# Fills of the pipelined slot loop moved to the score bank and the transpose bank

## The chip, the cores and the metric

The kernel runs on one core of one Trainium2 chip. The metric is the device time of one execution in microseconds (us). The engines named below are TensorE (PE; its weight loads are PEld), VectorE (DVE), ScalarE (ACT), GpSimd (POOL) and SyncE (SP), which issues all DMA. Each engine runs its own instructions in the order in which they are written, and semaphores order the engines against each other.

## The reference, cut to what matters

```python
def attn_layer(x, Wqkv, qs, ksc, Wo):
    q, k, v = jnp.split(x @ Wqkv, 3, -1)            # 16 heads of 64
    q = l2norm(q) * qs;  k = l2norm(k) * ksc        # then rotary with scales
    out = local_attention(q, k, v)                  # windows of 32, keys of own and previous window
    return out.reshape(b, n, INNER) @ Wo

def ffn_layer(x, g, bln, W1, b1, W2, b2):
    xn = (x - mu) / jnp.sqrt(var + 1e-05) * g + bln
    a, gate = jnp.split(xn @ W1 + b1, 2, -1)        # 341 + 341 columns
    return a * jax.nn.gelu(gate, approximate=False) @ W2 + b2

for i in range(6):                                  # the stack; it runs twice
    x = attn_layer(shift_tokens(x), ...) + x
    x = ffn_layer(shift_tokens(x), ...) + x
# x = x + 0.5*stack(layernorm(x)); x = x + global_attention(layernorm(x)); x = x + 0.5*stack(layernorm(x))
```

The input is 2 x 1024 tokens of 128 numbers, that is 16 tiles of 128 tokens. The stack of six layers runs before and after one softmax attention over all 1024 tokens of a sequence.

## The kernel before

Every stack is one long software pipeline of **slots**. A slot m is one tile and one group of four heads; there are 6 layers x 16 tiles x 4 groups = 384 of them (SLOTS), run twice (h = 0 and 1). Each engine has a function slot(h, m) that issues what it does in slot m for several earlier slots: PE makes the queries and keys of slot m (three 512-column products, L506 to L508, into QK2[m % 2]), transposes the probabilities of slot m-14 (L539), the rotated queries and keys of slot m-8 (L548, into TPS_), makes the scores of slots m-11 and m-10 in every odd m (mask L600, two halves L580, into both banks of S2), attention times values of slot m-15 (L619) and the values of slot m-12 (L656, last in the slot). ACT takes the exponentials of the pair in the even slot (L748: four activations for each of the two banks), and copies QT, KT (L739, L740) and VR (L732) and squares (L757). DVE opens an even slot with two row maxima and BIAS (L885, L889), then has the rotary products (L910 to L912, which read QK2), the copy PT (L932), the sums of squares (L948), and RSUM (L981). POOL adds (L431), scales keys (L438) and normalises probabilities (L425).

Two kinds of **fills** run beside the pipeline. The *up products* are the first product of the feed-forward layer: for each block of four tiles (16 slots) six products of three matmuls each (L643 to L645), three for the gate (part 1), then gelu on ACT (L801 with its table load, and L802, the load that brings the usual table back), then three for the other half. The *joined weights* WVO (L566) are made in slots 10 to 13 of each layer of 64 slots, half of a group ahead of the values and half behind them. Where each step of a block falls is written out by hand in the tables USUAL, BLOCK_21, BLOCK_22 and BLOCK_23: block b has its step at slot 16 b + at. In this text "slot 14" means a slot with m % 16 = 14.

In the kernel before, both kinds of fill are written to the bank of QK2 that slot m does not use (`bank`, L551). So PE waits in bank_free() (L553) until DVE has read slot m-1's queries and keys out of it, and the next slot's first product waits (L504) until DVE has read the fill. DVE reads an up product at L963 or L967, in the middle of its slot, and the joined weights at L972, followed by a wait and a memset (L974) that raises fill_read.

The normalised input XN of a block's four tiles (POOL L419) is transposed one tile per slot in slots 7, 8, 11 and 12 of the block (PE L524, DVE L925), split into a high part (ACT L796, slot 13) and a low part (POOL L446, slot 14), and used by the up products from slot 15 on. The last product of the feed-forward layer (`down`, L534) is in slots 10, 14, 2 and 6.

Of the kernel before, what the change touches and what calls it, by code (L numbers as in the profile page):

```python
# [11 lines left out]
ALU = mybir.AluOpType  # L12
# [84 lines left out]
def xn_item(m):  # L97

    for i in range(CT):
        b = block_at(m, "xnT", i)  # L100
        if b is not None:
            return b, i
# [42 lines left out]
SEG, FILL = running(has_segment), running(has_fill)  # L145

# [16 lines left out]
def build(nc, x, wq, wk, wv, wqkv, wvt, qk_rows, qk_swap_rows, wo, ln_g, ln_b, w1, b1, w2,  # L163
          rope_cos, rope_sin, ident, masks, out):
    with ExitStack() as ctx:
# [97 lines left out]
        wvo_half = sem("wvo_half"); scores_half = sem("scores_half"); wvo_ready = sem("wvo_ready"); tab_ready = sem("tab_ready")  # L263
# [28 lines left out]
        def _(sp):  # L292
# [38 lines left out]
            def slot(h, m):  # L331
# [152 lines left out]
        def _(pe):  # L484
# [4 lines left out]
            def slot(h, m):  # L489
# [5 lines left out]
                if slot_active(n):  # L495
# [8 lines left out]
                    if m > FIRST and has_fill(h, m - 1):  # L504
                        pe.wait_ge(fill_read, FILL[h, m - 1])
# [4 lines left out]
                if has_segment(h, m):  # L510
# [40 lines left out]
                bank = QK2[:, (m + 1) % 2, :]  # L551

                def bank_free():  # L553
                    if slot_active(m - 1):
                        pe.wait_ge(rotprod_done, N(m - 1) + 1)
                    elif FILL[h, m] > 1:
                        pe.wait_ge(fill_read, FILL[h, m] - 1)
# [35 lines left out]
                if pair:  # L593
# [34 lines left out]
                if wi is not None:  # L628
                    bank_free()
                    if wi[1] == 0:  # L630
                        pe.wait_ge(wv_in, 32 * (h * LAYERS + wi[0] + 1))
                    joined(0).then_inc(wvo_half, 1)
                u = up_item(m)
                if u is not None:
                    bank_free()
# [11 lines left out]
                s = m - LAG_V  # L647
                if slot_active(s):
                    l, T, g = s // LAYER, s // GROUPS, s % GROUPS
                    if s >= 1:  # L650
                        pe.wait_ge(v_ready, N(s))
                    if s % LAYER < GROUPS:
                        pe.wait_ge(wvo_ready, GROUPS * (h * LAYERS + l) + g + 1)
                    for w in range(WINS):
                        for i in range(GH):
                            last = mm(VPS[i * WIN:(i + 1) * WIN, w * P:(w + 1) * P], XTF[:, T % XTF_RING, w * WIN:(w + 1) * WIN], WVO[:, i, g, :],  # L656
                                      start=True, stop=True, skip_group_check=True)
                    last.then_inc(v_done, 1)
# [61 lines left out]
        def _(act):  # L720
# [4 lines left out]
            def slot(h, m):  # L725
# [68 lines left out]
                if b is not None:  # L794
                    act.wait_ge(xnT_ready, CT * (h * HBLOCKS + b) + CT)
# [54 lines left out]
        def _(dve):  # L850
# [23 lines left out]
            def slot(h, m):  # L874
# [39 lines left out]
                if has_segment(h, m):  # L914
# [5 lines left out]
                    if xi is not None:  # L920
# [4 lines left out]
                        dve.tensor_scalar(XN[:, i, :], MISC, LNG[:, l:l + 1], LNB[:, l:l + 1], ALU.mult, ALU.add).then_inc(xnT_ready, 1)  # L925
# [29 lines left out]

                u = up_item(m)
                if u is not None:
                    b, k, part = u
                    l = b // CT
                    dve.wait_ge(fill_done, FILL[h, m])  # L960
                    made, bias = QK2[:, (m + 1) % 2, :], B1[:, k, l, part:part + 1]
                    if part:
                        dve.tensor_scalar(GS[:, k, :], made, bias, None, ALU.add).then_inc(fill_read, 1)  # L963
                    else:
                        B = h * HBLOCKS + b
                        dve.wait_ge(gelu_ready, B + 1)
                        dve.scalar_tensor_tensor(HT[:, B % 2, k, :], made, bias, GS[:, k, :], ALU.add, ALU.mult).then_inc(fill_read, 1)  # L967
                wi = wvo_item(m)
# [183 lines left out]
```

## Time and profile before

| what | us |
|---|---|
| median of 3 runs (3729.94 to 3732.82) | 3731.04 |
| the profiled execution, its own time | 3728.12 |
| its span | 3726.3 |
| PE busy | 3440.7 (92%) |
| DVE busy | 2920.8 (78%) |
| ACT busy | 2782.3 (75%) |
| POOL busy | 2371.4 (64%) |

The profile of one execution has busy times by engine, groups of instructions by source line, the chain that ended last, and every instruction in order of time. A matmul's end is modelled, so in the timeline the distance between the starts of two matmuls is what a step costs PE, not the printed duration. The two pipelines take from 29.2 to 1712.1 and from 1945.3 to 3626.4 us (first to last L506); between and behind them lie the emptying slots and the global attention.

### The profile page before, as it was taken

What the parts mean: (1) busy time and instruction counts of PE and PEld (TensorE: products, weight loads), DVE (VectorE), ACT (ScalarE), POOL (GpSimd) and SP (SyncE); (2) the same over time, 40 slices, a digit from 0 to 9 for tenths busy, and PEclk for the clock granted to TensorE, in tenths of its full rate; (3) what the DMA queues carried; (4) which work ended last, traced back from release to release, by engine and by line L of the source; (5) the groups of instructions that cost most, each with busy time, mean ns of one, the idle gap of its engine ahead of it and who ended that gap; (6) DMA issues with size and microseconds to landing.
All of it is one profiled execution on the core that took longest, in us unless ns stands there. A gap on an engine that the chain in (4) does not pass through costs nothing.

```text
span 3726.3 us, 175219 instructions
## 1 busy us (share of the span) xinstructions
PE 3440.7 (92%) x72227; PEld 2589.2 (69%) x72227; DVE 2920.8 (78%) x8497; ACT 2782.3 (75%) x10046; POOL 2371.4 (64%) x3082
## 2 busy tenths in 40 slices
PE   5999999999999999999768999999999999999997
PEld 4777776777777777776446777777777776777775
DVE  6887887887887888886457887887887887887884
ACT  3887887887887787787226887787887887887884
POOL 6775775675675676675006766766766765775662
PEclk9999999999999999999788999999999999999998
DMA  3001001000100100100001001001001001000000
GB/s 85 16 13 26 20 10 31 19 12 20 30 10 20 27 14 21 27 13 9 3 6 38 11 17 30 13 16 28 17 16 29 16 17 27 18 16 10 10 10 16
DMA packets 167544, 73.28 MB, mean 20 GB/s; under 512 B 117720, under 2 KB 164320, under 8 KB 166752
## 3 DMA queue, kind: packets, MB, share of 16 engines
q1 hardware_dynamic: 166752, 62.07, 6.8%
q8 instruction: 577, 9.45, 1.1%
q14 instruction: 215, 1.76, 0.2%
HBM read 35.81 MB, written 1.05 MB: 10 GB/s over the span
## 4 chain that ended last, share of the span: by engine, by line
PE 40%; ACT 26%; issue 13%; POOL 11%; DVE 10%; DMA 0%; SPq 0%; POOLq 0%; DVEq 0%; ACTq 0%
ACT PR L748 13%; PE b_v L656 8%; PE b_s L580 5%; PE b_out L619 5%; POOL QKR L431 4%; PE b_t L548 3%; PE b_qk L506 3%; ACT SQ L757 3%; PE b_qk L643 2%; PE b_s L600 2%; PE b_pt L534 2%; ACT GS L801 2%; ACT VR L732 2%; POOL QKR L438 2%; DVE b_s L885 2%
## 5 line engine op out<-in xcount | busy, mean ns | idle before, releaser
L748 ACT ACTIVATE PR<-b_s,BIAS,RN 128x64 f32<-128x64 f32 x3072 | 1214.6, 425 | 77.7 <-DVE BIAS L889 70.9
L431 POOL TENSOR_TENSOR QKR<-QKC,QKS 128x512 f32<-128x512 f32 x768 | 984.0, 1281 | 14.6 <-DVE QKS L912 12.3
L732 ACT ACTIVATE VR<-b_v 128x512 f32<-128x512 f32 x724 | 449.9, 621 | 561.6 <-PE b_v L656 561.6
L656 PE MATMUL b_v<-WVO,XTF 128*32 128x128 f32 x24576 | 832.8, 275 | 3.6 <-issue 2.0
L656 PEld LDWEIGHTS b_v<-WVO,XTF 128*32 128x32 f32 x24576 | 649.2, 110 | 127.8 <-issue 99.8
L425 POOL TENSOR_TENSOR PR<-PR,RSUM 128x256 f32<-128x256 f32 x768 | 473.1, 616 | 409.8 <-DVE RSUM L981 409.0
L748 ACT ACTIVATION_READ_ACCUMULATOR PR<-b_s,BIAS,RN 128x1 f32 x3072 | 694.5, 226 | 0.0
L910 DVE TENSOR_TENSOR QKC<-b_qk,TABC 128x512 f32<-128x512 f32 x768 | 527.4, 687 | 119.8 <-ACT SQ L757 61.6
L757 ACT ACTIVATE SQ<-b_qk 128x512 f32<-128x512 f32 x768 | 484.0, 630 | 75.4 <-PE b_qk L508 75.2
L442 POOL TENSOR_TENSOR XTL<-XTF,XTH 128x128 fp32r<-128x128 f32 x192 | 88.0, 458 | 686.3 <-ACT XTH L784 578.6
L948 DVE TENSOR_REDUCE SS<-SQ 128x8 f32<-128x512 f32 x768 | 519.0, 676 | 0.0
L619 PE MATMUL b_out<-VR,PT 128*32 128x128 f32 x12096 | 494.8, 279 | 0.0
L438 POOL TENSOR_TENSOR QKR<-QKR,RN 128x256 f32<-128x256 f32 x768 | 472.4, 615 | 0.0
L548 PE MATMUL b_t<-IDF,QKR 128*128 128x128 f32 x3072 | 463.9, 274 | 0.8 <-ACT KT L740 0.8
L506 PE MATMUL b_qk<-WQH,XTH 128*128 128x512 f32 x768 | 386.5, 503 | 78.0 <-DVE GRS L974 48.0
L885 DVE TENSOR_REDUCE b_s<-b_s 128x4 f32<-128x256 f32 x768 | 323.7, 422 | 86.9 <-PE b_s L580 82.7
L548 PEld LDWEIGHTS b_t<-IDF,QKR 128*128 128x128 f32 x3072 | 362.1, 141 | 3.7 <-issue 2.7
L619 PEld LDWEIGHTS b_out<-VR,PT 128*32 128x32 f32 x12096 | 288.6, 109 | 99.3 <-issue 64.3
L580 PE MATMUL b_s<-KT,QT 64*32 64x64 f32 x24576 | 349.6, 222 | 0.6 <-PE b_s L580 0.2
L580 PEld LDWEIGHTS b_s<-KT,QT 64*32 64x32 f32 x24576 | 225.3, 106 | 157.7 <-issue 156.3
L932 DVE COPY PT<-b_pt 128x256 f32<-128x256 f32 x768 | 318.8, 415 | 3.8 <-PE b_pt L539 3.1
L912 DVE TENSOR_TENSOR QKS<-b_qk,TABS 128x256 f32<-128x256 f32 x768 | 318.4, 415 | 0.0
(143 smaller groups left out, 6007.6 us busy)
## 6 DMA issues: line engine op xcount, KB each, us to landing
WQR<-wqkv SPq DMA_DIRECT2D x48, 256.0 KB, 3.1
XSA<-X SPq DMA_DIRECT2D x384, 32.0 KB
XSA<-X SPq DMA_DIRECT2D x384, 31.8 KB
WVT<-wvt SPq DMA_DIRECT2D x12, 512.0 KB, 4.6
WO<-wo SPq DMA_DIRECT2D x12, 512.0 KB, 5.7
XSA<-X SPq DMA_DIRECT2D x336, 0.2 KB
W<-w SPq DMA_DIRECT2D x12, 341.0 KB, 3.2
W<-w SPq DMA_DIRECT2D x12, 128.0 KB
```

The costliest lines, as they stand in the source:

```text
L431: pool.tensor_tensor(QKR[:, n % QKR_RING, :], QKC[:, n % 2, :], QKS[:, n % 2, :], ALU.add).then_inc(rot_added, 1)
L438: pool.tensor_tensor(kk, kk, RN[:, T % 4, g, GH:].unsqueeze(2).to_broadcast([P, GH, DH]), ALU.mult).then_inc(rot_ready, 1)
L506: mm(QK2[:, n % 2, :], XTH[:, T % 2, :], WQH[:, q % WQ_RING, :], start=True, stop=False)
L548: last = tr(TPS_[:, i * P:(i + 1) * P], QKR[:, s % QKR_RING, i * P:(i + 1) * P], IDF[:, :])
L580: return mm(S2[rows, s % 2, i * KEYS:(i + 1) * KEYS], QT[dims, s % 4, pr, rows], keys, start=False, stop=True, skip_group_check=True)
L619: last = mm(OUTP[rows, 0:P], PT[:, s % 2, blk, rows], VR[:, vt, g, vw * P:(vw + 1) * P], start=(g == 0 and blk == 0), stop=(g == GROUPS - ...
L656: last = mm(VPS[i * WIN:(i + 1) * WIN, w * P:(w + 1) * P], XTF[:, T % XTF_RING, w * WIN:(w + 1) * WIN], WVO[:, i, g, :], start=True, stop= ...
L732: A(VR[:, (s // GROUPS) % 2, s % GROUPS, :], VPS[:, :], ACT.Copy).then_inc(v_ready, 1)
L748: e = A(PR[:, s % 4, :, i, :], S2[:, s % 2, i * KEYS:(i + 1) * KEYS].rearrange("p (a b) -> p a b", a=2), ACT.Exp, bias=BIAS[:, s % 2, i:i ...
L757: A(SQ[:, n % 2, :], QK2[:, n % 2, :], ACT.Square).then_inc(squared, 1)
L910: dve.tensor_tensor(qc, raw, tab(TABC, 0, DH), ALU.mult)
L948: dve.tensor_reduce(SS[:, T % 2, g, :], SQ[:, n % 2, :].rearrange("p (h d) -> p h d", d=DH), AX.X, ALU.add).then_inc(summed, 1)
```

## The change

Both fills leave QK2. An up product goes to the score bank S2[m % 2] and is issued last in the slot, behind the values; PE waits for the exponentials that read this bank and for the last up product read from the same bank, and in the next slot the mask product of the scores waits for DVE's read. In the usual block up products stand in even slots alone, so they use the first score bank. The joined weights go to TPS_; PE waits for the copy of this slot's queries and keys, and the next slot's transposes wait for DVE's read. DVE reads fills at the end of its slot, behind L1014 (in the cut diff only the lines that change their text are shown, and the moved values of PE by their first and last lines); the wait and memset behind the copy of WVO are gone, and fill_read takes the place of wvo_ready. The waits of QK2 for fills are gone.

XN is transposed two tiles in one slot, into the second half of PTB, in slots 7 and 8 of a block, and split in slots 9 and 10 (41 and 42 of the table). Each pipeline has three slots fewer at its end.

```diff
-USUAL = dict(stats=(21, 25, 29, 33), rstd=(36,), newton=(37,), xn=(38, 38), xnT=(39, 40, 43, 44), xnh=(45,), xnl=(46,),
-             up=(47, 48, 49, 52, 53, 54), gelu=(50,), down=(58, 62, 66, 70))
+USUAL = dict(stats=(21, 25, 29, 33), rstd=(36,), newton=(37,), xn=(38, 38), xnT=(39, 40), xnh=(41,), xnl=(42,),
+             up=(46, 48, 50, 52, 54, 56), gelu=(50,), down=(58, 62, 66, 70))
 BLOCK_21 = dict(USUAL, down=(57, 58, 61, 62))
-BLOCK_22 = dict(USUAL, up=(47, 48, 49, 51, 52, 53), down=(55, 56, 57, 58))
-BLOCK_23 = dict(stats=(20, 24, 28, 32), rstd=(33,), newton=(33,), xn=(34, 34), xnT=(35, 36, 37, 38), xnh=(38,), xnl=(39,),
-                up=(39, 40, 41, 43, 44, 45), gelu=(42,), down=(46, 47, 48, 49))
+BLOCK_22 = dict(USUAL, up=(46, 47, 48, 49, 50, 51), gelu=(48,), down=(53, 54, 55, 56))
+BLOCK_23 = dict(stats=(20, 24, 28, 32), rstd=(33,), newton=(33,), xn=(33, 34), xnT=(34, 35), xnh=(35,), xnl=(35,),
+                up=(37, 38, 39, 40, 41, 42), gelu=(39,), down=(43, 44, 45, 46))
-FIRST, END = -4, SLOTS + 34
+FIRST, END = -4, SLOTS + 31
+def bank_read(h, m):
+    return max((FILL[h, k] for k in range(FIRST, m) if k % 2 == m % 2 and up_item(k) is not None), default=0)
...
@@ sync @@
-                    sp.wait_ge(wvo_ready, GROUPS * (L + 1))
+                    sp.wait_ge(fill_read, FILL[h, LAYER * l + WVO_AT + GROUPS - 1])
@@ tensor, slot @@
-                    if m > FIRST and has_fill(h, m - 1):
-                        pe.wait_ge(fill_read, FILL[h, m - 1])
                     mm(QK2[:, n % 2, :], XTH[:, T % 2, :], WQH[:, q % WQ_RING, :], start=True, stop=False)
...
-                        last = tr(MISC, XN[:, i, :], IDF[:, :])
+                        for k in range(2):
+                            last = tr(PTB[:, (2 + k) * P:(3 + k) * P], XN[:, i + k, :], IDF[:, :])
...
+                    if wvo_item(m - 1) is not None:
+                        pe.wait_ge(fill_read, FILL[h, m - 1])
                     for i in range(4):
                         last = tr(TPS_[:, i * P:(i + 1) * P], QKR[:, s % QKR_RING, i * P:(i + 1) * P], IDF[:, :])
...
-                        last = mm(bank[:, i * P:(i + 1) * P], WVT[dims, q, :], WO[dims, q, :], start=True, stop=True, skip_group_check=True)
+                        last = mm(TPS_[:, i * P:(i + 1) * P], WVT[dims, q, :], WO[dims, q, :], start=True, stop=True, skip_group_check=True)
...
+                    if up_item(m - 1) is not None:
+                        pe.wait_ge(fill_read, FILL[h, m - 1])
                     for b in range(2):
                         mm(S2[:, b, 0:GH * KEYS], IDB[:, :], MASK[:, kind, :], start=True, stop=False, skip_group_check=True)
...
-                    bank_free()
+                    if slot_active(m - LAG_T):
+                        pe.wait_ge(qkT_ready, N(m - LAG_T) + 1)
                     if wi[1] == 0:
...
+                s = m - LAG_V
+                if slot_active(s):
...
+                    last.then_inc(v_done, 1)
+
                 u = up_item(m)
                 if u is not None:
-                    bank_free()
+                    pe.wait_ge(exp_done, N(min(m - LAG_EXP, SLOTS - 1)) + 1)
+                    if bank_read(h, m):
+                        pe.wait_ge(fill_read, bank_read(h, m))
...
-                    mm(bank, wh, XNH[:, :], start=True, stop=False)
-                    mm(bank, wh, XNL[:, :], start=False, stop=False)
-                    mm(bank, wl, XNH[:, :], start=False, stop=True).then_inc(fill_done, 1)
+                    mm(S2[:, m % 2, :], wh, XNH[:, :], start=True, stop=False)
+                    mm(S2[:, m % 2, :], wh, XNL[:, :], start=False, stop=False)
+                    mm(S2[:, m % 2, :], wl, XNH[:, :], start=False, stop=True).then_inc(fill_done, 1)
@@ scalar, slot @@
-                    act.wait_ge(xnT_ready, CT * (h * HBLOCKS + b) + CT)
+                    act.wait_ge(xnT_ready, 2 * (h * HBLOCKS + b) + 2)
+                    if h or b:
+                        act.wait_ge(fill_done, fills(h * HBLOCKS + b - 1, 5))
                     A(XNH[:, :], XN[:, :, :].rearrange("p a b -> p (a b)"), ACT.Copy).then_inc(xn_high, 1)
@@ vector, slot @@
-                        dve.tensor_scalar(XN[:, i, :], MISC, LNG[:, l:l + 1], LNB[:, l:l + 1], ALU.mult, ALU.add).then_inc(xnT_ready, 1)
+                        for k in range(2):
+                            last = dve.tensor_scalar(XN[:, i + k, :], PTB[:, (2 + k) * P:(3 + k) * P], LNG[:, l:l + 1], LNB[:, l:l + 1], ALU.mult, ALU.add)
+                        last.then_inc(xnT_ready, 1)
...
-                    made, bias = QK2[:, (m + 1) % 2, :], B1[:, k, l, part:part + 1]
...
+                    made, bias = S2[:, m % 2, :], B1[:, k, l, part:part + 1]
-                    dve.tensor_copy(WVO[:, :, g, :], QK2[:, (m + 1) % 2, :].rearrange("p (i c) -> p i c", i=GH)).then_inc(wvo_ready, 1)
-                    dve.wait_ge(wvo_ready, GROUPS * (h * LAYERS + l) + g + 1)
-                    dve.memset(GRS[:, 0, 1:2], 0.0).then_inc(fill_read, 1)
+                    dve.tensor_copy(WVO[:, :, g, :], TPS_[:, :].rearrange("p (i c) -> p i c", i=GH)).then_inc(fill_read, 1)
```

## Rows read from the trace of the kernel before

**Rows 1.** L506 alone by stretch (length, PE, PEld, clock): block, four slots, four joined.

```profile
992.70:1062.30 69.60, 7.91 (x16) 2.98 (x16) 1.00 0.06 15
977.20:992.80 15.60, 2.01 (x4) 0.74 (x4) 1.00 0.12 29
898.20:923.20 25.00, 1.93 (x4) 0.74 (x4) 1.00 0.07 18
```

**Rows 2.** The same block, all engines: length, PE, PEld, DVE, ACT, POOL busy, clock.

```profile
992.70:1062.30 69.60, 67.02 (x1490) 50.88 (x1486) 58.96 (x168) 56.93 (x207) 52.25 (x68) 1.00 0.06 15
```

**Rows 3.** Timeline of PE, slot 1 of a block: start, us, engine, line, operation, [idle before].

```profile
1006.64 0.47 PE L506 MATMUL b_qk<-WQH,XTH 128*128 128x512 f32 x1 [0.30 <-DVE GS L963]
...
1007.41 0.27 PE L519 MATMUL b_pt<-IDF,XSA 128*128 128x128 f32 x1
1007.52 0.38 PE L539 MATMUL b_pt<-IDF,PR 128*128 128x128 f32 x2
...
1008.17 0.38 PE L600 MATMUL b_s<-MASK,IDB 128*128 128x256 bf16 x2
...
1009.83 0.51 PE L643 MATMUL b_qk<-XNH,W1H 128*128 128x512 f32 x1
1010.17 0.40 PE L644 MATMUL b_qk<-XNL,W1H 128*128 128x512 f32 x1
1010.40 0.39 PE L645 MATMUL b_qk<-XNH,W1L 128*128 128x512 f32 x1
1010.73 1.08 PE L656 MATMUL b_v<-WVO,XTF 128*32 128x128 f32 x32
1011.74 0.50 PE L506 MATMUL b_qk<-WQH,XTH 128*128 128x512 f32 x1
```

**Rows 4.** Timeline of PE, slots 8 and 9 of a block without up products.

```profile
969.58 0.50 PE L506 MATMUL b_qk<-WQH,XTH 128*128 128x512 f32 x1
...
972.67 0.50 PE L506 MATMUL b_qk<-WQH,XTH 128*128 128x512 f32 x1
...
974.59 0.38 PE L600 MATMUL b_s<-MASK,IDB 128*128 128x256 bf16 x2 [0.18 <-ACT PR L748]
...
977.25 0.51 PE L506 MATMUL b_qk<-WQH,XTH 128*128 128x512 f32 x1
```

**Rows 5.** Timeline of DVE behind an up product in slot 0.

```profile
1005.76 0.74 DVE L963 TENSOR_SCALAR GS<-b_qk,B 128x512 f32<-128x512 f32 x1
```

**Rows 6.** Timeline of ACT around the gelu, slots 3 to 5.

```profile
1016.69 0.65 ACT L732 ACTIVATE VR<-b_v 128x512 f32<-128x512 f32 x1
...
1022.14 0.40 ACT L748 ACTIVATE PR<-b_s,BIAS,RN 128x64 f32<-128x64 f32 x1
...
1024.69 0.44 ACT L748 ACTIVATE PR<-b_s,BIAS,RN 128x64 f32<-128x64 f32 x1
```

**Rows 7.** Timeline of PE, slot 10 with joined weights.

```profile
899.11 0.83 PE L534 MATMUL b_pt<-W,HT 128*128 128x128 f32 x6
899.78 0.38 PE L539 MATMUL b_pt<-IDF,PR 128*128 128x128 f32 x2
...
901.11 0.71 PE L566 MATMUL b_qk<-WO,WVT 64*128 64x128 f32 x4
901.74 1.08 PE L656 MATMUL b_v<-WVO,XTF 128*32 128x128 f32 x32
...
904.46 0.47 PE L506 MATMUL b_qk<-WQH,XTH 128*128 128x512 f32 x1 [1.00 <-DVE GRS L974]
```

**Rows 8.** Timeline of DVE, slots 11 and 12 with joined weights.

```profile
910.94 0.40 DVE L885 TENSOR_REDUCE b_s<-b_s 128x4 f32<-128x256 f32 x1
```

**Rows 9.** Timeline of ACT, slot 12 with joined weights.

```profile
911.57 0.41 ACT L748 ACTIVATE PR<-b_s,BIAS,RN 128x64 f32<-128x64 f32 x1 [1.54 <-DVE BIAS L889]
...
913.38 0.40 ACT L740 ACTIVATE KT<-b_t 128x256 f32<-128x256 f32 x1
```

**Rows 10.** Timeline of PE in the last block of the run.

```profile
3709.40 0.80 PE L643 MATMUL b_qk<-XNH,W1H 128*128 128x512 f32 x1 [0.84 <-DVE HT L967]
```

More of the change, by code:

```diff
@@ L97, in xn_item @@
 def xn_item(m):
-    for i in range(CT):
+    for i in range(CT // 2):
         b = block_at(m, "xnT", i)
         if b is not None:
-            return b, i
+            return b, 2 * i
 def down_item(m):
@@ L262, in build @@
         wq_high = sem("wq_high"); wq_ready = sem("wq_ready"); w1_high = sem("w1_high"); w1_ready = sem("w1_ready")
-        wvo_half = sem("wvo_half"); scores_half = sem("scores_half"); wvo_ready = sem("wvo_ready"); tab_ready = sem("tab_ready")
+        wvo_half = sem("wvo_half"); scores_half = sem("scores_half"); tab_ready = sem("tab_ready")
         xT_full = sem("xT_full"); xT_high = sem("xT_high"); xT_low = sem("xT_low")
@@ L549, in slot @@
                     last.then_inc(rotT_done, 1)
[L551 to L557, printed above, removed]
                 wi = wvo_item(m)
@@ L632, in slot @@
                     joined(0).then_inc(wvo_half, 1)
+                s = m - LAG_V
+                if slot_active(s):
+                    l, T, g = s // LAYER, s // GROUPS, s % GROUPS
+                    if s >= 1:
+                        pe.wait_ge(v_ready, N(s))
+                    if s % LAYER < GROUPS:
+                        pe.wait_ge(fill_read, FILL[h, LAYER * l + WVO_AT + g])
+                    for w in range(WINS):
+                        for i in range(GH):
+                            last = mm(VPS[i * WIN:(i + 1) * WIN, w * P:(w + 1) * P], XTF[:, T % XTF_RING, w * WIN:(w + 1) * WIN], WVO[:, i, g, :],
+                                      start=True, stop=True, skip_group_check=True)
+                    last.then_inc(v_done, 1)
                 u = up_item(m)
                 if u is not None:
-                    bank_free()
+                    pe.wait_ge(exp_done, N(min(m - LAG_EXP, SLOTS - 1)) + 1)
+                    if bank_read(h, m):
+                        pe.wait_ge(fill_read, bank_read(h, m))
                     b, k, part = u
@@ L642, in slot @@
                     wh, wl = [w[:, part, k * P:(k + 1) * P] for w in (W1H, W1L)]
-                    mm(bank, wh, XNH[:, :], start=True, stop=False)
-                    mm(bank, wh, XNL[:, :], start=False, stop=False)
-                    mm(bank, wl, XNH[:, :], start=False, stop=True).then_inc(fill_done, 1)
[L647 to L658, printed above, removed]
+                    mm(S2[:, m % 2, :], wh, XNH[:, :], start=True, stop=False)
+                    mm(S2[:, m % 2, :], wh, XNL[:, :], start=False, stop=False)
+                    mm(S2[:, m % 2, :], wl, XNH[:, :], start=False, stop=True).then_inc(fill_done, 1)
                 if wi is not None:
@@ L954, in slot @@
                     dve.tensor_scalar(SSC[:, T % 2, :, :], SS[:, T % 2, :, :], 1e-24, None, ALU.max).then_inc(rn_guard, 1)
[L956 to L960, printed above, removed]
-                    made, bias = QK2[:, (m + 1) % 2, :], B1[:, k, l, part:part + 1]
[L962 to L968, printed above, removed]
-                if wi is not None:
-                    l, g = wi
-                    dve.wait_ge(fill_done, FILL[h, m])
-                    dve.tensor_copy(WVO[:, :, g, :], QK2[:, (m + 1) % 2, :].rearrange("p (i c) -> p i c", i=GH)).then_inc(wvo_ready, 1)
-                    dve.wait_ge(wvo_ready, GROUPS * (h * LAYERS + l) + g + 1)
-                    dve.memset(GRS[:, 0, 1:2], 0.0).then_inc(fill_read, 1)
                 s = m - LAG_SUM
@@ L1014, in slot @@
                     dve.scalar_tensor_tensor(r, lv, 1.5, r, ALU.add, ALU.mult).then_inc(rstd_ready, 1)
+                u = up_item(m)
+                if u is not None:
+                    b, k, part = u
+                    l = b // CT
+                    dve.wait_ge(fill_done, FILL[h, m])
+                    made, bias = S2[:, m % 2, :], B1[:, k, l, part:part + 1]
+                    if part:
+                        dve.tensor_scalar(GS[:, k, :], made, bias, None, ALU.add).then_inc(fill_read, 1)
+                    else:
+                        B = h * HBLOCKS + b
+                        dve.wait_ge(gelu_ready, B + 1)
+                        dve.scalar_tensor_tensor(HT[:, B % 2, k, :], made, bias, GS[:, k, :], ALU.add, ALU.mult).then_inc(fill_read, 1)
+                wi = wvo_item(m)
+                if wi is not None:
+                    l, g = wi
+                    dve.wait_ge(fill_done, FILL[h, m])
+                    dve.tensor_copy(WVO[:, :, g, :], TPS_[:, :].rearrange("p (i c) -> p i c", i=GH)).then_inc(fill_read, 1)
                 d = down_item(m)
```

## The prediction

> **What bounds the kernel now.** I read the busy times by stretch first, to find a unit that repeats. It is a block of 16 slots, 69.6 us long [rows 1]; the clock granted there is 1.00, and PE is busy 67.0 us, DVE 59.0, ACT 56.9, POOL 52.3 [rows 2]. So PE is nearest to the bound. Then I read PE's timeline by the distances between starts, since the printed ends are modelled. That shows how much of the 69.6 us is PE's work and how much is waiting inside the slots.
>
> Slot 1 runs from 1006.64 to 1011.74, 5.10 us; the tile transpose L519 is 0.11 of it, the up product 0.90 (L643 1009.83 to L656 1010.73) [rows 3]. A bare odd slot is then 4.09. Slot 8 takes 3.09 with one tile transpose, so a bare even slot is 2.98 [rows 4]. A down product is 0.67 (L534 to L539) [rows 7]. A block is 8 x (2.98 + 4.09) + 8 x 0.11 + 4 x 0.67 = 60.1 us, and six up products of 0.90 make it 65.5. The block has 69.6, so PE waits 4.1 us in it.
>
> The waits are of three kinds. The first is QK2: the up product waits for the rotary products, and the next L506 for the fill's read, as the 0.30 in slot 1 [rows 3]. The second is the copy behind the joined weights: L506 idles 1.00 us in each of their slots [rows 7]. The third is ACT: in slot 9 the mask product starts 1.92 us into the slot (974.59), in slot 1 1.53, so it waited 0.39 [rows 3, 4]. Four slots with joined weights take 25.0 us against 15.6 without [rows 1], 9.4 us more, of which the work is 8 halves x 0.63 = 5.0 [rows 7].
>
> **Part 1: the up product behind the values, in even slots.** The waits for QK2 go. The price of the product itself also changes with its place. Its first distance is 0.34, the second 0.23, and the third, to the values, 0.33 [rows 3]. The neighbours there are products on 64x32 and 128x32 weights, its own are 128x128. In the new place it stands between the values and L506, whose weights are also 128x128, so there are two changes of shape fewer: 3 x 0.23, taken as 0.70. The bounds are 0.70 and 0.90, both from rows 3; I take 0.70, since a distance between equal shapes is what will stand there.
>
> The Trainium skill (TensorEngine Tiling (Array Packing), Key Properties) says that changing the tiling mode drains the engine. By that rule the two changes saved are worth about 0.1 us each and the time is the forecast's; without it each product still costs 0.90 and the time is that of the first rival. The 0.34 and 0.33 against 0.23 agree with the rule.
>
> New PE work of a block: 60.1 + 6 x 0.70 = 64.3 us. Then the waits that remain or arise.
>
> The mask in the next odd slot waits for DVE's read. The fill ends 0.1 us after PE has gone on (L645 starts at 1010.40 and takes 0.39, L656 starts at 1010.73 [rows 3]); the read is 0.74 [rows 5]. So it is over at about 0.9 us of the odd slot. The mask comes at 1.53, less 0.1 for the shape, so there are 0.5 us to spare: nothing. Behind the read on DVE are queued the rotary products, PT, the sums, RSUM and then the row maxima of the next pair, for which ACT waits. They start up to 0.9 us later than now. The ring from one mask to the next is scores (1.7), maxima to exponentials (910.94 to 911.57, 0.63 [rows 8, 9]), first to second bank (1022.14 to 1024.69, 2.55 [rows 6]), the second bank (1.8 with its release), about 6.7 to 6.9 us. Two slots with an up product last 7.07 + 0.70 = 7.8 at least. So maxima up to 0.9 late cost nothing.
>
> Slots 12 and 13 have no up product, and ACT bounds that pair: 7.67 us (969.58 to 977.25, the same pattern [rows 4]) against 7.18 of PE work, 0.5 wait. Slots 8 and 9 lose theirs, as slot 8 becomes longer.
>
> The gelu now waits for a read at the end of its own slot 2, but on ACT the second exponentials, VR, SQ and XTH stand before it, so it comes later than the read in any case. From VR of slot 3 to the exponentials of slot 4 ACT takes 5.45 us (1016.69 to 1022.14 [rows 6]). VR comes some 4.9 us after slot 2 begins (its row is 4.95 after 1011.74 [rows 3, 6]); slots 2 and 3 will last 4.35 + 4.1 = 8.45, so the exponentials start 1.9 us into slot 4. They read the bank until 1.9 + 1.8 = 3.7, and the up product could start at 2.98: a new wait of 0.7. The second bank is free 2.55 later, at 6.25; slot 4 is then 4.4 long, so the mask of slot 5 starts at 1.85 instead of 1.43: 0.4. Together 1.1 us.
>
> Sum: 64.3 + 0.5 + 1.1 = 65.9; 66.0 with 0.1 for POOL, whose low split XNL moves from slot 14 to slot 10, ahead of the weight splits there. Bounds for POOL are 0 and 0.5. A block gains 69.6 - 66.0 = **3.6 us**. 21 blocks of each pipeline have all six products in full slots: 42 x 3.6 = 151. Block 21, in the emptying slots, I take at 2: 4 in all.
>
> **Part 2: joined weights.** The copy is read at the end of its slot, and the next transposes wait for it at about 1.0 us of their slot: hidden. What is late next: the maxima open DVE's slot 12 behind the copy (0.1 + 0.7), exponentials start 0.63 later, KT starts 1.81 after these and takes 0.40 [rows 8, 9]: 3.65 us. The joined weights wait for KT and could start at 2.0 (2.98 less the values): 1.7 us of new wait. Slot 14 has the same delay and no joined weights, and its up product comes after it. Slot 10 has its maxima in time and waits 0.4. Odd slots copy KT before the second scores end: nothing. So four slots cost 5.0 + 1.7 + 0.4 more, less the 0.5 that the pair 12 and 13 waits anyway: 6.6 against 9.4, **2.8 us** a layer, 12 layers: 34. Bounds: 0.7 (the wait in slot 10 and in slot 14 as in slot 12) and 4.4 (none of these waits), so 8 and 53.
>
> **Part 3: two tiles at once, the split earlier.** The number of transposes and of DVE's operations is unchanged, and slots 7 and 8 have room. XNH waits for the last up product of the block before, one slot earlier. Nothing.
>
> **Part 4: the ends.** In the emptying slots an up product waits 0.84 us for the read of the one before [rows 10]; two banks now alternate. Some 20 such waits give 17 us. Against it, in block 22 the gelu comes a slot ahead of the reciprocal deviation of the last block; gelu and its two table loads are about 4 us of the 5.45 [rows 6], some 3.5 of them in the chain, 7 in two pipelines. Gain 10; bounds 0 and 20.
>
> **The sum.** 151 + 4 + 34 + 10 = 199. From the profiled execution's 3728.1: 3529; the median of the runs lies 2.9 above it, so **3532 us**.
>
> **The rivals.**
> 1. *The product costs 0.90 wherever it stands.* 288 x 0.2 = 58: 3590. Against it stand the distances in rows 3; for it, that no row shows an up product followed by L506 without a wait. 0.20.
> 2. *ACT binds every pair.* ACT's 56.9 us are 86% of 66.0. Should the 0.5 us of the pairs without products stay in the pairs with them (late maxima behind the read), this is 6 x 0.5 x 46 = 138: 3670. It decides once the maxima are over 0.9 us late. 0.10.
> 3. *Slower: the score bank is handed back late.* The mask, and with it all PE work of the odd slot, stands behind DVE's read, and DVE has 59.0 of 66.0 us to do. If DVE reaches the read 1.5 us after the product is done, 0.5 is covered and the mask waits 1.0: 288 us more, 3820. It makes the kernel slower from 0.7 us of wait per product. Against it: DVE's idle time, 10.6 us in the block, lies mostly at the ends of the slots, where the read comes. 0.06.
> 4. *Better:* ACT catches up in slots 4 and 12, and neither waits: 1.1 x 46 + 20 = 70 less, 3462. 0.05.
> 5. The freed waits turn up elsewhere and nothing moves: 3731. 0.03.
>
> The forecast itself, 3497 to 3567, has 0.56. The range 3490 to 3605 takes in the first rival too, 0.76, and with the bounds of parts 2 and 4 about 0.80. Faster by over 0.2% (7 us, about what a measurement can tell from no change) 0.91, within 0.03, slower 0.06.
>
> **What would show it.** Blocks of 66 us in the timeline of PE. L504's waits gone; three distances of 0.23 behind the values (0.34 at the first is a change of shape that stays). The read of a fill from 0.1 to 0.85 of the odd slot and the mask at 1.4 to 1.5. An up product that waits for ACT in slot 4 alone. Joined weights in slot 12 that wait for KT. I am wrong if masks wait for L963 or L967, or if the maxima start over 0.9 us behind the scores.

## The result, and the profile after

The changed kernel has a median of 3546.11 us (3540.83 to 3556.60, 4 runs) beside 3730.49 us for the kernel before on the same chip: a ratio of 0.9515 (95% interval 0.9498 to 0.9533). It is 184 us faster. The forecast was 3532 us, 199 less than before; the time lies 14 us above it and inside the range. The profiled execution took 3542.43 us, its span is 3540.6. One of the six executions of e9_filled_wait below took 5161 us at a granted clock of 0.57; it counts in the median given there (3544 us without it) and not in the ratio.

The page of the kernel after: busy time, share of the span and instructions of each engine, then the chain of work that ended last.

```profile
PE 3341.7 (94%) x72227; PEld 2618.5 (74%) x72227; DVE 2879.5 (81%) x8445; ACT 2769.6 (78%) x10046; POOL 2369.9 (67%) x3082
...
PE 68%; ACT 17%; POOL 6%; issue 5%; DVE 3%; DMA 0%; SPq 0%; POOLq 0%; DVEq 0%; ACTq 0%
```

PE's busy time fell by only 99 us, and its share rose from 92 to 94%. The chain runs through PE for 68% of the span; in the kernel before it was 40%.

The same stretches as in [rows 1], L509 alone (this is L506 of the kernel before): length, PE, PEld, clock. First a block, then slots 10 to 13 without joined weights, then with them.

```profile
949.15:1015.20 66.05, 7.38 (x16) 2.99 (x16) 1.00 0.06 15
933.65:949.15 15.50, 2.01 (x4) 0.74 (x4) 1.00 0.11 29
...
2683.50:2705.65 22.15, 2.00 (x4) 0.74 (x4) 1.00 0.08 21
```

The same block with all engines, as [rows 2]: length, PE, PEld, DVE, ACT, POOL busy, clock.

```profile
949.15:1015.20 66.05, 65.20 (x1494) 51.75 (x1490) 57.13 (x165) 56.59 (x207) 52.18 (x68) 1.00 0.06 15
```

A block takes 66.05 us where it took 69.6, and PE is busy in 65.2 of them. The four slots with joined weights take 22.15 where they took 25.0, but only in the layers in which the clock stays at 1.00; more on this below.

The timeline of PE, end of slot 0 and start of slot 1, as [rows 3].

```profile
1025.71 1.06 PE L643 MATMUL b_v<-WVO,XTF 128*32 128x128 f32 x30
1026.70 0.51 PE L659 MATMUL b_s<-XNH,W1H 128*128 128x512 f32 x1
1027.04 0.40 PE L660 MATMUL b_s<-XNL,W1H 128*128 128x512 f32 x1
1027.28 0.39 PE L661 MATMUL b_s<-XNH,W1L 128*128 128x512 f32 x1
1027.51 0.40 PE L509 MATMUL b_qk<-WQH,XTH 128*128 128x512 f32 x1
1027.74 0.40 PE L510 MATMUL b_qk<-WQL,XTH 128*128 128x512 f32 x1
...
1028.97 0.38 PE L600 MATMUL b_s<-MASK,IDB 128*128 128x256 bf16 x2
```

The timeline of DVE, the read of this product, as [rows 5].

```profile
1027.71 0.75 DVE L1010 TENSOR_SCALAR GS<-b_s,B 128x512 f32<-128x512 f32 x1 [0.51 <-PE b_s L661]
```

The up product stands behind the values with distances of 0.34, 0.24 and 0.23. The next slot's L509 follows without a wait, and its own distance to L510 is 0.23, where it is 0.34 in a slot that opens behind the values. The read lasts from 0.20 to 0.95 of the odd slot, and the mask comes at 1.46, with no idle time of PE in front of it.

### The profile page after: what moved, and what is told of

Read it like the earlier page. It is cut to its first block, busy times and chain, and to the rows that moved or that the text cites. A ratio compares the mean times of both kernels' runs of the same rounds, so it can differ in the third digit from the quotient of the medians.

```text
span 3540.6 us, 175222 instructions
## 1 busy us (share of the span) xinstructions
PE 3341.7 (94%) x72227; PEld 2618.5 (74%) x72227; DVE 2879.5 (81%) x8445; ACT 2769.6 (78%) x10046; POOL 2369.9 (67%) x3082
## 4 chain that ended last, share of the span: by engine, by line
PE 68%; ACT 17%; POOL 6%; issue 5%; DVE 3%; DMA 0%; SPq 0%; POOLq 0%; DVEq 0%; ACTq 0%
PE b_v L643 14%; PE b_out L619 8%; ACT PR L751 7%; PE b_s L578 7%; PE b_t L554 7%; PE b_qk L509 5%; PE b_qk L510 3%; PE b_qk L511 3%; PE b_pt L538 3%; PE b_pt L543 3%; PE b_s L659 3%; POOL QKR L436 3%; PE b_s L600 2%; ACT GS L806 2%; PE b_t L564 2%
## 5 line engine op out<-in xcount | busy, mean ns | idle before, releaser
L643 PEld LDWEIGHTS b_v<-WVO,XTF 128*32 128x32 f32 x24576 | 665.8, 110 | 46.8 <-issue 6.4
L619 PE MATMUL b_out<-VR,PT 128*32 128x128 f32 x12096 | 495.4, 279 | 0.0
L509 PE MATMUL b_qk<-WQH,XTH 128*128 128x512 f32 x768 | 363.9, 474 | 20.3 <-DVE QKS L917 9.8
L619 PEld LDWEIGHTS b_out<-VR,PT 128*32 128x32 f32 x12096 | 289.1, 109 | 99.6 <-issue 64.8
```

The source lines that it names most:

```text
L509: mm(QK2[:, n % 2, :], XTH[:, T % 2, :], WQH[:, q % WQ_RING, :], start=True, stop=False)
L619: last = mm(OUTP[rows, 0:P], PT[:, s % 2, blk, rows], VR[:, vt, g, vw * P:(vw + 1) * P], start=(g == 0 and blk == 0), stop=(g == GROUPS - ...
```

## The experiments

Block lengths below are distances between starts of the first product of a slot, in the same blocks of each kernel. "Middle" is the time from the last such product of the first pipeline to the first of the second (233.2 us before, 224.8 after), "tail" that behind the last one (100.0 and 88.5). A run's ratio is against the kernel before on that run's own chip and is known to about 0.0015 to 0.0024, so the difference of two runs' times is known to 8 to 11 us (an estimate from these intervals); the windows and slot lengths of the profiled executions agree among like blocks to some 0.1 us. The clock is counted in the ten layers behind the first one of each pipeline, since in those first layers short stretches at the lower clock also stand in the kernel before (0.79 over their slots 10 to 13).

**e1_up_only: the changed kernel with the joined weights back in QK2.**

```diff
-                        last = mm(TPS_[:, i * P:(i + 1) * P], WVT[dims, q, :], WO[dims, q, :], start=True, stop=True, skip_group_check=True)
+                        last = mm(QK2[:, (m + 1) % 2, i * P:(i + 1) * P], WVT[dims, q, :], WO[dims, q, :], start=True, stop=True, skip_group_check=True)
...
-                    if slot_active(m - LAG_T):
-                        pe.wait_ge(qkT_ready, N(m - LAG_T) + 1)
+                    pe.wait_ge(rotprod_done, N(m - 1) + 1)
```

> The changed kernel with one part undone: the joined weights are made in QK2 again, with the old waits on the rotary products and of the next L506, and are read in the middle of DVE's slot. Theory (clock): in the changed kernel the joined weights bring 9.4 - 6.65 = 2.75 us a layer, 33 us in all, but PE's new wait of 1.44 us in slot 12 is followed in five layers by a granted clock of 0.5, which costs 11 us, so the part is worth 22: here about 3568 us, blocks without joined weights 66.05, four slots with them 25, clock 1.00 from the second layer to the last. Rival (density): the clock falls because the blocks are denser, whatever stands in slot 12: then it falls here too, and the time is about 3580.

Measured: 3565.38 us, ratio 0.9563 (0.9547 to 0.9579). The windows of the first product: four slots with joined weights, and a block.

```profile
863.05:887.35 24.30, 1.90 (x4) 0.74 (x4) 1.00 0.07 19
961.90:1028.00 66.10, 7.39 (x16) 2.99 (x16) 1.00 0.06 15
```

The block is that of the changed kernel, so its 3.6 us come from the up products and the transposes, not from the joined weights. The four slots take 24.3, not 25.0, though their joined weights are in QK2 as before. About 0.5 of this is DVE's wait and memset behind the copy, which this run leaves out as the changed kernel does (PE idles 0.88 us in each slot where it idled 1.00); the rest are the tile transposes of XN that have gone from slots 11 and 12. The clock is 1.00 in all ten layers, so the falls of the changed kernel come with the joined weights in TPS_, and not with PE's denser blocks. Against this kernel the changed one is 19 us faster: that is what the new bank for the joined weights is worth in it, the memset not counted.

**e2_joined_only: the kernel before with the joined weights in TPS_.**

```diff
-                        last = mm(bank[:, i * P:(i + 1) * P], WVT[dims, q, :], WO[dims, q, :], start=True, stop=True, skip_group_check=True)
+                        last = mm(TPS_[:, i * P:(i + 1) * P], WVT[dims, q, :], WO[dims, q, :], start=True, stop=True, skip_group_check=True)
...
-                    bank_free()
+                    if slot_active(m - LAG_T):
+                        pe.wait_ge(qkT_ready, N(m - LAG_T) + 1)
```

> The kernel before with the joined weights alone moved to TPS_ and read at the end of DVE's slot. Theory (clock): four slots with them take 22.1 to 22.3 instead of 25.0, the wait for KT in slot 12 is about 1.4 us, and in some layers the clock falls to 0.5 behind it: 3730 - 33 + up to 11, 3697 to 3708. Rival (density): the blocks are as loose as before, so the clock stays at 1.00: 3697.

Measured: 3699.71 us, ratio 0.9924 (0.9906 to 0.9941), by which it gains 28 us (27 by the medians). The edit also takes out the memset behind the copy. The windows of L506 in two layers' four slots, then PE's timeline in slot 12.

```profile
886.86:909.10 22.24, 2.00 (x4) 0.74 (x4) 1.00 0.08 21
1172.17:1194.41 22.24, 2.00 (x4) 0.74 (x4) 1.00 0.08 20
```

```profile
901.32 0.71 PE L568 MATMUL b_t<-WO,WVT 64*128 64x128 f32 x4 [1.33 <-ACT KT L743]
```

The new wait for KT is there, 1.33 us long, and the four slots gain 2.76 us. In none of ten layers does the clock fall. So a new wait in slot 12 does not bring a fall each time.

**e3_split_only: the kernel before with two tiles transposed at once and the split in slots 9 and 10.**

```diff
-USUAL = dict(stats=(21, 25, 29, 33), rstd=(36,), newton=(37,), xn=(38, 38), xnT=(39, 40, 43, 44), xnh=(45,), xnl=(46,),
+USUAL = dict(stats=(21, 25, 29, 33), rstd=(36,), newton=(37,), xn=(38, 38), xnT=(39, 40), xnh=(41,), xnl=(42,),
...
-                        last = tr(MISC, XN[:, i, :], IDF[:, :])
+                        for k in range(2):
+                            last = tr(PTB[:, (2 + k) * P:(3 + k) * P], XN[:, i + k, :], IDF[:, :])
```

> The kernel before with the two-tile transposes and the split in slots 9 and 10 alone. Prediction's step: nothing, 3730. Rival (the split frees POOL and PE): in slot 15 the up product no longer waits for XNL (0.25 us in each block) and in slot 0 of two blocks in four the rotary products come 0.6 us sooner, as XNL and a weight split no longer follow each other on POOL: 0.25 x 48 + 0.6 x 24 = 26 less, 3704.

Measured: 3700.91 us, ratio 0.9935 (0.9920 to 0.9950), by which it gains 24 us (26 by the medians). The windows of L506, slots 15 and 0 of a block; the same two in the kernel before take 5.35 and 4.85.

```profile
1055.95:1061.15 5.20, 0.50 (x1) 0.19 (x1) 1.00 0.13 28
1061.15:1065.35 4.20, 0.50 (x1) 0.19 (x1) 1.00 0.01 2
```

The block takes 69.0 to 69.1 us, where the same blocks took 69.3 to 69.9. Taken alone this part is not nothing. In the trace of before, POOL's low split L446 of this block runs from 1068.35 to 1069.62, in slot 15, and the first up product starts at 1069.73, right behind it. With the split four slots earlier this delay is gone from slot 15 and what POOL has to do next is no longer late for slot 0.

**e4_joined_behind: the changed kernel with the first half of the joined weights behind the values in even slots.**

```diff
-                if wi is not None:
+                if wi is not None and m % 2:
...
                    joined(0).then_inc(wvo_half, 1)
...
+                if wi is not None and m % 2 == 0:
+                    if slot_active(m - LAG_T):
+                        pe.wait_ge(qkT_ready, N(m - LAG_T) + 1)
...
+                    joined(0).then_inc(wvo_half, 1)
                if wi is not None:
                    pe.wait_ge(wvo_half, GROUPS * (h * LAYERS + wi[0]) + wi[1] + 1)
```

> The changed kernel with the first half of the joined weights behind the values in even slots, so that the values run while PE would wait for KT. Theory (clock): slot 12 with joined weights takes 5.0 to 5.2 instead of 5.91, PE's longest wait there is under 0.8 us and the clock stays at 1.00 in the layers: 12 x 0.75 + 11 = 20 less than the changed kernel, 3526. Rival (density): slot 12 is shorter but the clock falls as often: 3537.

Measured: 3521.70 us, ratio 0.9450 (0.9436 to 0.9465), 24 us less than the changed kernel. The windows of L509, four slots, and PE's timeline in slot 12.

```profile
854.25:875.25 21.00, 1.99 (x4) 0.74 (x4) 1.00 0.08 22
```

```profile
868.37 1.48 PE L564 MATMUL b_t<-WO,WVT 64*128 64x128 f32 x8 [0.57 <-ACT KT L749]
```

With the 1.0 us of the values ahead of it, 0.57 is left of the wait for KT, and none of the ten layers shows a clock under 1.00. Twelve times 1.15 us and the 11 us of the clock are the 24.

**e5_up_ahead: the changed kernel with the up product ahead of the values.** Same bank, same waits, other place.

```diff
+                u = up_item(m)
+                if u is not None:
...
                 s = m - LAG_V
                 if slot_active(s):
...
                     last.then_inc(v_done, 1)
-
-                u = up_item(m)
-                if u is not None:
...
```

> The changed kernel with the up product ahead of the values in its slot, all else the same. Theory (change of shape costs 0.1 us each): in slots 2, 6 and 14, where ACT has long read the bank, the slot and the odd one behind it together take 0.2 us more than in the changed kernel (8.50 becomes 8.70 for slots 14 and 15). In slots 0, 4 and 8 PE also waits for the exponentials, 0.4, 1.1 and 0.3 us, now with the values behind it. In all 3.0 us a block, 48 blocks: about 3690. Rival (the product costs the same in both places): slots 14 and 15 keep 8.50, and only the ACT waits are added: 1.8 a block, 3632.

Measured: 3662.17 us, ratio 0.9820 (0.9796 to 0.9844). PE's timeline in slots 14 and 15.

```profile
1043.04 0.64 PE L619 MATMUL b_out<-VR,PT 128*32 128x128 f32 x16
1043.62 0.50 PE L646 MATMUL b_s<-XNH,W1H 128*128 128x512 f32 x1
...
1044.52 1.08 PE L659 MATMUL b_v<-WVO,XTF 128*32 128x128 f32 x32
1045.53 0.50 PE L509 MATMUL b_qk<-WQH,XTH 128*128 128x512 f32 x1
1045.87 0.40 PE L510 MATMUL b_qk<-WQL,XTH 128*128 128x512 f32 x1
```

The product takes 0.90 here, 0.81 in its place behind the values. The step to it, L619 to L646, is 0.58, where L619 to the values is 0.46; L509 to L510 is 0.34, where it is 0.23 behind the product. These three make 0.32, and slots 14 and 15 together are 0.35 longer than in the changed kernel, more than the 0.2 of the theory. Six times 0.32 are 1.9 of the 2.7 us that the block grows, and the other 0.8 is waiting, where the theory had 1.8: the product asks for the first score bank 1.0 us sooner, and slot 4 grows from 4.32 to 5.41, since ACT's exponentials there come no earlier.

**e6_double_read: the changed kernel, each up product read twice by DVE.** The first read goes to a tile that nobody uses.

```diff
+                    dve.tensor_scalar(DUMP[:, k + 3 * part, :], made, bias, None, ALU.add)
                     if part:
                         dve.tensor_scalar(GS[:, k, :], made, bias, None, ALU.add).then_inc(fill_read, 1)
```

> The changed kernel with each up product read twice by DVE, first into a tile nobody uses: the hand-over of the score bank is 0.66 us longer. Theory (0.5 us to spare at the mask, 0.9 at the row maxima): the mask of the odd slots waits 0.2 to 0.3 us and nothing else: 1.5 us a block, 3546 + 70 = 3616. Rival (late row maxima bind at once): each read costs its whole 0.66: 4.0 a block, 3730.

Measured: 3624.36 us, ratio 0.9719 (0.9695 to 0.9743). The timeline of slot 15, DVE and PE; lines are later by one here.

```profile
1040.83 0.75 DVE L1010 TENSOR_SCALAR DUMP<-b_s,B 128x512 bf16<-128x512 f32 x1 [0.63 <-PE b_s L662]
...
1041.50 0.74 DVE L1012 TENSOR_SCALAR GS<-b_s,B 128x512 f32<-128x512 f32 x1
...
1042.38 0.38 PE L601 MATMUL b_s<-MASK,IDB 128*128 128x256 bf16 x2 [0.23 <-DVE GS L1012]
```

The read costs 0.67 more, the mask comes 0.39 later (slots 15, 1, 3, 7 and 9 take 4.42 us rather than 4.03 to 4.24), so about 0.3 of the added time was free, less than the 0.5 of the prediction: a mask that waits starts 0.14 behind the end of the read (1042.24 to 1042.38), and in slot 15 of the changed kernel it starts 0.40 behind it, at 1.36 of the slot and not at 1.43. A block is 67.2 long, 1.2 more, 55 us in 46 blocks; 20 us more lie in the middle and the tail (234.4 and 98.6). The even slots keep their lengths but for slot 4, which falls from 4.32 to 3.93, as slot 3 ahead of it is 0.39 longer and its wait for ACT is over sooner. So even with DVE this late ACT does not become the bound of the pairs with up products, as rival 2 had it. A mask that waits for the read does lengthen its slot, which is rival 3's mechanism; it takes a second read to bring it about, and at this size the kernel is still faster than before.

**e7_no_gelu: the changed kernel, a copy in place of gelu and no table loads.** It leaves gelu out of the computation.

```diff
-                    A(gs, gs, ACT.Gelu).then_inc(gelu_ready, 1)
-                    act.preload_act_table_set(TABLES)
+                    A(gs, gs, ACT.Copy).then_inc(gelu_ready, 1)
```

> The changed kernel with a copy in place of gelu and without its two table loads: this leaves gelu out of the computation. Theory (ACT is 2.6 us late in slots 4 and 5): slot 4 goes from 4.32 to 3.8, slot 5 from 4.48 to 4.13: 0.9 a block and a little at the ends: 3546 - 44 = 3502. Rival (the waits there come from the copies that DVE takes over around the gelu): slots 4 and 5 stay: 3540.

Measured: 3508.64 us, ratio 0.9409 (0.9386 to 0.9432), 37 us less than the changed kernel. The windows of L509, the block.

```profile
947.10:1012.30 65.20, 7.39 (x16) 2.99 (x16) 1.00 0.06 15
```

Slot 4 falls from 4.32 to 3.80 and slot 5 from 4.48 to 4.13; no other slot moves. So the waits of slots 4 and 5 are ACT's lateness from the gelu and its tables, 0.87 us a block. The clock still falls in five layers.

**e8_values_dve: e4, and slot 12's values copied by DVE in blocks without joined weights.**

```diff
+def dve_values(m):
+
+    return gelu_holds(m, 2) or (m % BLOCK == 12 and wvo_item(m) is None and m < SLOTS)
...
-                    if not gelu_holds(m, 2):
+                    if not dve_values(m):
                         values(m)
```

> The kernel with the joined weights behind the values (3522), and in slot 12 without joined weights the copy VR on DVE instead of ACT. Theory (ACT bounds the pair of slots 12 and 13, which has no up product): the pair goes from 7.67 to 7.2 us in 36 blocks: 16 less, 3506. Rival (DVE is as late as ACT): the pair keeps 7.67, 3522.

Measured: 3509.52 us, ratio 0.9410 (0.9392 to 0.9429), 12 us less than e4 and 37 less than the changed kernel. PE's timeline in slots 12 and 13.

```profile
992.14 0.50 PE L514 MATMUL b_qk<-WQH,XTH 128*128 128x512 f32 x1
995.34 0.50 PE L514 MATMUL b_qk<-WQH,XTH 128*128 128x512 f32 x1
996.90 0.38 PE L605 MATMUL b_s<-MASK,IDB 128*128 128x256 bf16 x2
999.56 0.50 PE L514 MATMUL b_qk<-WQH,XTH 128*128 128x512 f32 x1
```

The pair takes 7.42 here and 7.22 in two blocks of three, where it took 7.67. So the pair without up products was bound by ACT, and one copy of 0.5 us less on ACT frees it.

**e9_filled_wait: the changed kernel with twelve small products in slot 12's wait.**

```diff
                 if wi is not None:
+                    if wi[1] == 2:
+                        pe.wait_ge(rotprod_done, N(m - 1) + 1)
+                        for _ in range(FILLER):
+                            mm(QK2[:, (m + 1) % 2, 0:GH * KEYS], IDB[:, :], MASK[:, 0, :], start=True, stop=True, skip_group_check=True)
```

> The changed kernel with twelve small products in slot 12 of each layer with joined weights, put where TensorE sits idle 1.44 us for the copy of the keys. They go to the score-like bank of queries and keys that nobody reads before the next product overwrites it, at about 0.11 us each, 1.3 us in all. Nothing is taken away and the wait for the copy stays, only as work. Theory: the granted clock falls because TensorE stands still there, so with the wait filled no layer shows a clock of 0.5, all twelve sets of four slots take 22.1 us, and the time is 11 below the changed kernel: 3535. Rival: the clock falls because of something else in these slots (the joined products in their new place, or TensorE's load as a whole, which the fillers only raise): the same or more falls and 3546 or more. Second rival: the fillers end later than the copy of the keys (they wait for the rotary products); then slot 12 grows by what they are late, 12 times.

Measured: 3545.19 us, ratio 0.9512 (0.9500 to 0.9525), as the changed kernel. PE's timeline in slot 12, then the windows of the first product over four slots.

```profile
2697.44 1.48 PE L633 MATMUL b_qk<-MASK,IDB 128*128 128x256 bf16 x12 [1.02 <-DVE QKS L922]
2698.85 0.71 PE L565 MATMUL b_t<-WO,WVT 64*128 64x128 f32 x4
```

```profile
855.65:878.78 23.13, 1.99 (x4) 0.74 (x4) 1.00 0.08 21
```

The second rival's condition came true: the fillers wait 1.02 us for the rotary products and end after KT, so the four slots take 23.13 rather than 22.14, twelve times 0.99 or 12 us. But no layer falls to the lower clock, and that gives 11 back. The load on PE is higher than in the changed kernel and the falls are gone, which speaks against a theory by which they come from PE's load. Ten layers of one execution are few, as with the full pause about half of them fall.

**e10_values_three: e8, and slot 3's values copied by DVE.**

```diff
-    return gelu_holds(m, 2) or (m % BLOCK == 12 and wvo_item(m) is None and m < SLOTS)
+    return gelu_holds(m, 1) or gelu_holds(m, 2) or (m % BLOCK == 12 and wvo_item(m) is None and m < SLOTS)
...
-                        values(m + 1)
                         squares(m + 1)
```

> The best version so far (first joined half behind the values, slot 12's values copied by VectorE), and also the values of slot 3 copied by VectorE, which ScalarE copies between the second exponentials of slot 2 and the gelu. Theory: slots 4 and 5 wait because ScalarE comes late from the gelu, 0.5 and 0.35 us; its copy takes about 0.5 us, so both waits shrink to about 0.1 together, the block from 65.65 to 65.0 and the kernel by 0.7 x 46 = 32, to 3478. Rival: VectorE is asked for the copy at the start of slot 3, behind the read of the up product and ahead of the rotary products and of the row maxima; if the read of slot 2's product and the copy together are late, the maxima for slot 4 come 0.5 later, ScalarE starts slot 4 no earlier, and the time stays at 3510.

Measured: 3508.37 us, ratio 0.9420 (0.9407 to 0.9433), as e8. The timeline of ACT in slots 3 and 4.

```profile
957.71 0.60 ACT L771 ACTIVATE SQ<-b_qk 128x512 f32<-128x512 f32 x1 [0.36 <-PE b_qk L516]
...
962.62 0.40 ACT L762 ACTIVATE PR<-b_s,BIAS,RN 128x64 f32<-128x64 f32 x1
```

The time is the rival's, but for another reason than either text had. Slot 3 starts at 956.80; the squares must wait for its third product and start 0.91 later, exactly as in e8, and with the copy gone ACT stands idle 0.36 us in front of them. Then come the squares, the high part of a tile, the gelu and its loads, and the exponentials of slot 4 start 4.91 behind the squares. Moving the squares behind the gelu might free slots 4 and 5; that was not tried.

## Why the prediction was right or wrong

**The bound.** PE within the slots was right: every slot that changed did so by PE's own work or by a wait of PE.

**Part 1, the price of the product.** Right. A slot 0 of 3.80 against a bare one of 2.99 makes 0.81, and the odd slot behind is 0.09 shorter; net 0.72 for a forecast of 0.70. Rival 1 (0.90 everywhere) is out. The rule cited from the Trainium skill (TensorEngine Tiling (Array Packing), Key Properties) agrees with e5: there three steps at a change of shape are longer by 0.12, 0.09 and 0.11 us.

**Part 1, the waits.** The block was forecast at 66.0 and takes 66.05. The mask does not wait; the free time in front of it is about 0.3 (e6), not 0.5. Slots 12 and 13 take 7.67, as forecast, and e8 shows that ACT is why. Slot 4's new wait for ACT stands in these rows of PE, with slot 4 from 1040.14 to 1044.46, and of ACT:

```profile
1040.14 0.50 PE L509 MATMUL b_qk<-WQH,XTH 128*128 128x512 f32 x1
...
1043.65 0.51 PE L659 MATMUL b_s<-XNH,W1H 128*128 128x512 f32 x1 [0.45 <-ACT PR L751]
...
1044.46 0.39 PE L509 MATMUL b_qk<-WQH,XTH 128*128 128x512 f32 x1
```

```profile
1041.94 0.40 ACT L751 ACTIVATE PR<-b_s,BIAS,RN 128x64 f32<-128x64 f32 x1
```

The exponentials start 1.8 us into the slot (forecast 1.9), and e7 gives both waits as 0.52 and 0.35, so 0.87 against a forecast of 1.1. The maxima did not bind ACT (rival 2), the read of the score bank was never late (rival 3), and the gain did not vanish (rival 5). Rival 4, in which neither slot 4 nor slot 12 waits, is out as well. That the block comes out within 0.05 us is in part luck. Its waits are 1.3 us (0.87 by e7, 0.45 by e8), where the forecast had 1.6 and 0.1 for POOL, and the 64.75 that are left for PE's work are 0.45 more than the 64.3 of the forecast: two misses that cancel.

**Part 2, the joined weights.** The four slots were forecast at 25.0 - 2.8 = 22.2 and take 22.14 where the clock is whole. The wait for KT in slot 12 was forecast at 1.7 and is 1.44; slot 12 waits, as said. The wait in slot 10 was forecast at 0.4 and is 0.17. With both waits shorter the sum still fits, so the work of the joined weights was put some 0.4 us too low: here too two misses cancel. The term of 34 us was mis-sized all the same: the clock takes 11 us of it. (The 19 us against e1 are less again, since e1 keeps 0.7 us in each layer that the memset and the transposes of part 3 gave.) Nothing in the prediction asked what a new pause of PE does to its clock. These are the windows of L509 over the four slots in the layers 1 to 5 of the first pipeline and 1 of the second; the clock is the figure behind PEld.

```profile
313.14:336.85 23.71, 2.29 (x4) 0.85 (x4) 0.93 0.08 20
586.20:609.92 23.72, 2.28 (x4) 0.85 (x4) 0.93 0.08 20
859.36:883.07 23.71, 2.28 (x4) 0.84 (x4) 0.93 0.08 19
1132.97:1158.17 25.20, 2.28 (x4) 0.84 (x4) 0.86 0.07 18
1407.75:1429.89 22.14, 1.99 (x4) 0.74 (x4) 1.00 0.08 21
2136.71:2161.91 25.20, 2.28 (x4) 0.84 (x4) 0.86 0.07 19
...
```

Three times 1.57 and twice 3.06 us above 22.14 make 10.8. PE's timeline shows where it lies.

```profile
873.72 0.71 PE L564 MATMUL b_t<-WO,WVT 64*128 64x128 f32 x4 [1.44 <-ACT KT L743]
874.36 1.08 PE L643 MATMUL b_v<-WVO,XTF 128*32 128x128 f32 x32
875.37 1.08 PE L564 MATMUL b_t<-WO,WVT 64*128 64x128 f32 x4
876.38 0.79 PE L509 MATMUL b_qk<-WQH,XTH 128*128 128x512 f32 x1
876.97 0.63 PE L510 MATMUL b_qk<-WQL,XTH 128*128 128x512 f32 x1
...
879.15 0.38 PE L600 MATMUL b_s<-MASK,IDB 128*128 128x256 bf16 x2
```

The joined weights behind the values take 1.08 rather than 0.71 and L509 0.79 rather than 0.50; from the mask on all is as usual. In this layer the lower level lasts from behind the values of slot 12 to the transposes of slot 13.

**Part 3, two tiles and an earlier split.** "Nothing" was wrong as a statement on the edit: alone it is worth 24 us (e3). The 4.1 us of waiting that I read in a block had a share, in slots 15 and 0, that I put down to QK2 and that was the late split. It did not harm the sum, since the new block was built up from PE's work and not from waits removed, so that every old wait was taken out whatever its cause. How much of part 3 is left within the changed kernel was not tried.

**Part 4, the ends.** 10 forecast, with 4 for block 21; the middle and the tail together are 8.4 + 11.5 = 20 us shorter, and not for the reason given. These are the tails of the kernel before and of the changed one: length, PE, PEld, DVE, ACT, POOL busy, clock.

```profile
3626.36:3726.30 99.94, 76.17 (x1287) 54.84 (x1283) 44.86 (x141) 47.06 (x151) 25.08 (x34) 0.85 0.06 16
3452.10:3540.60 88.50, 65.46 (x1281) 49.44 (x1279) 44.74 (x139) 45.82 (x147) 23.76 (x33) 0.93 0.07 18
```

The up products' waits for DVE's read [rows 10] did shrink, from 5.5 to 1.8 us in the tail, but the time in which PE is not busy hardly did (23.8 and 23.0 us there, 62.1 and 62.7 in the middle): the transposes of XN now wait 6.8 us for POOL where they waited 3.1 (L524 before, L528 after). What fell is PE's busy time, by 10.7 us in the tail for almost the same products, with the clock at 0.93 rather than 0.85. The clock moves from kernel to kernel here: with the same edit of the ends the tail took 88.5 us at 0.93 (the changed kernel) and 93.4 at 0.85 (e8). So a good part of the 20 us is the granted clock, which the prediction did not have; that the term is of the right order is luck.

**The sum.** The profiled execution is 186 us below that of before. The ends gave 6 more than forecast, with the clock's help. The two pipelines gave 80 + 86 = 166 where parts 1 and 2 have 185: 11 us of the 19 missing are the clock, and some 4 may be idle time inside the rows of value products, put down to "issue", which grew from 2.0 to 4.2 us in the page's group of these matmuls and on other lines too. The last 4 I have not traced.

## What to carry to other kernels

Build the new unit up from the bound engine's work, by the distances between starts, and add the waits that remain, rather than subtract the waits that the edit names: the sum holds even where the old waits had another cause. Afterwards compare each term with its own measurement and not only the sum, as two misses can cancel. Put a fill where its neighbours have the shape of its own operands, and where the reader of its bank has time until the next writer. A pause that is new on TensorE costs more than its length if the clock falls behind it, so look at the granted clock of the changed kernel's stretches as well as at their length; here work put into the pause (e9), or moving what waits behind other work (e4), left no fall.

## What was not expected of the hardware

The granted clock fell to 0.5, 1.2 GHz, for short times behind a pause of 1.44 us in an otherwise full stream of matmuls. Kernels with that pause in slot 12 (the changed one, e5, e6, e7) have ten such layers each behind their first ones, and the clock fell in 5, 3, 5 and 5 of them; the four slots then took 1.6 us more, once 2.1, or about 3.1. In e2 the pause is 1.33 us, in e9 1.02, in e4, e8 and e10 0.57, and in none of their ten layers each did it fall. All this is from one profiled execution of each kernel. The Trainium skill (TensorE: Matmul & The Clock Gate, HAM oscillation) describes kernels in which pauses that recur in a loop bring the half clock back again and again; the trace agrees in kind. What decides between two layers with the same pause stays open.
